# Per-head state products as 32x32 tiles, and the first and last channel mix in two parts

**Profile.** One profiled execution on the slowest core, in us unless ns is written; L12 is line 12 of the kernel. 1 busy time (PEld: TensorE's weight loads), 2 busy tenths in 40 slices (PEclk: granted clock), 3 DMA queues, 4 the chain that ended last, 5 costly groups with the idle time before them and its releaser, 6 DMA issues.

```text
span 346.8 us, 10332 instructions
## 1 busy us (share of the span) xinstructions
PE 325.5 (94%) x3861; PEld 312.9 (90%) x3861; DVE 302.0 (87%) x693; ACT 211.3 (61%) x418; POOL 161.3 (47%) x270
## 2 busy tenths in 40 slices
PE   0869999899999999999999999999999999999874
PEld 0759999899999999999999999999999999999864
DVE  3898997999899998989899898989999897898843
ACT  3675557567657657657757757656766657455352
POOL 4384463435627282644727183563736171414140
PEclk9999999999999999999999999999999999999999
DMA  7611010000101020200202020110000000000001
GB/s 259 221 30 28 9 32 2 33 2 10 54 3 62 2 62 2 62 3 2 62 3 62 2 61 2 22 43 32 3 4 30 2 32 2 33 2 32 33 0 60
DMA packets 11664, 12.15 MB, mean 35 GB/s; under 512 B 992, under 2 KB 11232, under 8 KB 11616
## 3 DMA queue, kind: packets, MB, share of 16 engines
q1 hardware_dynamic: 11328, 11.44, 10.4%
q10 hardware_dynamic: 288, 0.07, 0.1%
HBM read 7.31 MB, written 4.19 MB: 33 GB/s over the span
## 4 chain that ended last, share of the span: by engine, by line
PE 84%; DVE 8%; issue 3%; ACT 2%; POOL 1%; DMA 1%; DVEq 0%; ACTq 0%; POOLq 0%
PE bank L903 36%; PE bank L895 24%; PE bank L887 6%; PE bank L973 5%; PE bank L987 5%; PE bank L1000 4%; PE bank L963 2%; PE bank L1010 2%; DVE stats L524 1%; DMA x<-in_x 1%; DVE xrT L551 1%; DVE xk_lo L556 1%; DVE dT L535 1%; DVE xkT L544 1%; ACT xn L294 1%
## 5 line engine op out<-in xcount | busy, mean ns | idle before, releaser
L213 POOL TENSOR_TENSOR xr_lo<-xrT,xr_hi 128x512 fp32r<-128x512 f32 x32 | 54.3, 1697 | 95.0 <-ACT xr_hi L314 93.7
L294 ACT ACTIVATE xn<-x,shift,rstd 128x256 f32<-128x256 f32 x96 | 52.2, 593 | 12.7 <-POOL shift L209 12.7
L222 POOL TENSOR_TENSOR state_bd<-state,mask 128x256 f32<-128x256 f32 x31 | 27.8, 898 | 39.2 <-DVE state L620 37.2
L606 DVE TENSOR_TENSOR attn<-bank,decay 128x512 f32<-128x512 f32 x64 | 40.4, 677 | 1.0 <-PE bank L973 0.6
L895 PE MATMUL bank<-xk_hi,w_hi 128*128 128x256 f32 x128 | 38.3, 299 | 1.9 <-DVE xk_lo L556 1.9
L903 PE MATMUL bank<-w_hi,xr_hi 128*128 128x256 f32 x128 | 39.0, 305 | 0.5 <-POOL xr_lo L213 0.4
L524 DVE BATCH_NORM_STATS2 stats<-x 128x6 f32<-128x256 f32 x96 | 35.7, 413 | 4.2 <-DMA x<-in_x 4.0
L903 PE MATMUL bank<-w_hi,ka_hi 128*128 128x256 f32 x128 | 36.5, 285 | 2.8 <-DVE ka_lo L562 2.8
L887 PE MATMUL bank<-ident,xn 128*128 128x128 f32 x192 | 30.0, 280 | 9.7 <-ACT xn L294 9.7
L202 POOL TENSOR_TENSOR var_eps<-moments,eps 128x2 f32<-128x2 f32 x48 | 20.6, 428 | 38.3 <-DVE moments L528 38.1
L895 PE MATMUL bank<-xa_hi,w_hi 128*128 128x256 f32 x128 | 36.8, 287 | 0.0
(11 more groups left out here) (80 smaller groups left out, 1071.2 us busy)
## 6 DMA issues: line engine op xcount, KB each, us to landing
x<-in_x SPq DMA_DIRECT2D x16, 256.0 KB, 3.0
x_out<-y SPq DMA_DIRECT2D x16, 256.0 KB, 2.6
w_f<-in_w SPq DMA_DIRECT2D x7, 256.0 KB, 5.4
decay<-in_decay SPq DMA_DIRECT2D x1, 512.0 KB, 6.4
decq<-in_decq SPq DMA_DIRECT2D x1, 256.0 KB, 6.0
deck<-in_deck SPq DMA_DIRECT2D x1, 256.0 KB, 6.1
mask<-in_mask SPq DMA_DIRECT2D x1, 128.0 KB, 5.7
ident<-in_ident ACTq DMA_DIRECT2D x1, 64.0 KB, 2.6
```

The costliest lines, as they stand in the source:

```text
L213: pool.tensor_tensor(xr_lo[f][n % 2][:], xrT[f][n % 2][:], xr_hi[f][n % 2][:].bitcast(F32), ALU.subtract).then_inc(xr_lo_ready[f], 1)
L222: pool.tensor_tensor(state_bd[1 - c][:], state[c][:].unsqueeze(2).broadcast_to([P, G, HG, HD]), mask[:], ALU.mult).then_inc(state_bd_ready ...
L294: act.activation(xn[s][n % 2][:, t, :], x[n % len(x)][:, t, :], ACT.Identity, bias=shift[s][n % 2][:, t:t + 1], scale=rstd[s][n % 2][:, t: ...
L606: dve.tensor_tensor(attn[r][:], bank[B_SCORES[r]][:].rearrange("p (g c i) -> p g c i", g=G, c=TILES), decay[:, r, :, :].unsqueeze(2).broad ...
```

**Starting point.**

| | before |
|---|---|
| median of 3 runs | 348.6 us |
| the profiled execution: its time | 348.72 us |
| its span in the trace | 346.8 us |
| PE busy | 325.5 us (94%) |
| DVE busy | 302.0 us (87%) |
| ACT busy | 211.3 us (61%) |
| POOL busy | 161.3 us (47%) |
| granted TensorE clock | 1.00 throughout |

**Task.**

```python
x = x + 0.5 * ffn(layernorm(x))      # FFN1
x = x + retention(layernorm(x))      # RET
x = x + 0.5 * ffn(layernorm(x))      # FFN2, same weights as FFN1

def ffn(x):                          # channel mix; x_prev is the token before
    xr = mu_r * x + (1 - mu_r) * x_prev
    xk = mu_k * x + (1 - mu_k) * x_prev
    return sigmoid(xr @ W_r.T) * (square(relu(xk @ W_k.T)) @ W_v.T)

def step(S, q, k, v):                # one head of 8, 32 channels, one chunk
    o = ((q @ k.T) * decay) @ v + (q * decay_q) @ S
    S = decay_s * S + (k * decay_k).T @ v
    return S, o                      # the heads' o, side by side, @ Wo
```

**Patch.** 32x32 state products, and parts at both ends.

Retention: `spread_state`, `state_bd` and the mask go. `inter` reads the scaled 32x32 states directly, one matmul for each head and chunk, after both states of the block have been scaled. Heads of half g write partitions rotated by g quadrants, each half into a PSUM bank of its own, and the rows of `Wo` are permuted on the host to fit. `outer` does both chunks in one go, right behind the scores. For block 0's FFN1 and block 15's FFN2 the steps are done in two halves, with a semaphore of their own for the first half, and the last store is made in two parts.

```diff
-            def inter(c, n):
-                if c == 0:
-                    pe.wait_ge(q_ready, n + 1)
-                    pe.wait_ge(state_bd_ready[0], n)
...
-                else:
-                    pe.wait_ge(state_bd_ready[1], n + 1)
-                for g in range(G):
-                    mm = pe.matmul(halves(B_OT)[:, g, c * P:(c + 1) * P], state_bd[c][:, g, :, :].rearrange("p h e -> p (h e)"),
-                                   qT[:, g, c * P:(c + 1) * P], start=(c == 0 and g == 0), stop=(c == 1),
-                                   skip_group_check=True)
-                mm.then_inc(inter_done[c], 1)
+            def quadrant(g, r):
+                q = (r + g) % HG
+                return slice(q * HD, (q + 1) * HD)
+
+            def inter(n, first=False):
+                pe.wait_ge(q_ready, n + 1)
+                for c in range(TILES):
+                    pe.wait_ge(state_scaled[c], n + 1)
+                for c in range(TILES):
+                    for g in range(G):
+                        for r in range(HG):
+                            rows = slice(r * HD, (r + 1) * HD)
+                            mm = pe.matmul(bank[B_OT + g][quadrant(g, r), c * P:(c + 1) * P], state_dec[c][rows, g, :],
+                                           qT[rows, g, c * P:(c + 1) * P], start=(first and c == 0), stop=(not first and c == 1),
+                                           skip_group_check=True)
+                mm.then_inc(inter_done, 1)
...
-                            mm = pe.matmul(halves(B_OT)[r * HD:(r + 1) * HD, g, c * P:(c + 1) * P], vrow[:, c, cols],
-                                           attn[r][:, g, c, :], start=False, stop=(c == 0), skip_group_check=True)
+                            mm = pe.matmul(bank[B_OT + g][quadrant(g, r), c * P:(c + 1) * P], vrow[:, c, cols],
+                                           attn[r][:, g, c, :], start=(first and c == 0), stop=(not first and c == 1),
+                                           skip_group_check=True)
...
+            def hidden_in_parts(f, n, step):
+                g = min(step, 1)
+                pe.wait_ge(signal(xk_lo_ready, "xk_lo", f, g), count(n, g))
...
+                for m in range(2) if step == 0 else [step - 1]:
+                    b, cols = (B_HID_1[f] if m else B_HID[f]), slice(m * P, (m + 1) * P)
+                    for j, (wt, xt) in enumerate(((w_hi[W_K], hi), (w_lo[W_K], hi), (w_hi[W_K], lo))):
+                        mm = pe.matmul(halves(b)[:, m, :], wt[:, g, cols], xt[:, g, :], start=(g == 0 and j == 0), stop=(g == 1 and j == 2))
+                if step > 0:
+                    mm.then_inc(signal(hid_psum, "hid", f, step - 1), 1)
...
+    rows = np.concatenate([np.roll(np.arange(P).reshape(HG, HD), g, axis=0).reshape(-1) + g * P for g in range(G)])
```

The programs of the four engines are written in a new order, and the PSUM banks are dealt out anew. In the main loop (blocks of FFN1 from 6 on) TensorE's small-tile work now stands like this; the lines left out are 128x128 work and waits:

```diff
             for i in range(6, 16):
+                outer(i - 4)
...
+                inter(i - 4, first=True)
+                gate(FFN1, i - 2, 1)
+                intra(i - 4)
...
-                intra(i - 4)
-                outer(1, i - 4)
-                inter(1, i - 4)
...
                 scores(i - 3, 0, first=True)
                 scores(i - 3, 3)
                 scores(i - 3, 1)
                 scores(i - 3, 2, last=True)
...
-                inter(0, i - 3)
-                outer(0, i - 3)
```

More of the change, by code:

```diff
@@ L160, in split_low, with signal, count, span @@
             engine.tensor_tensor(w_lo[w][:], w_f32[w][:], w_hi[w][:].bitcast(F32), ALU.subtract).then_inc(w_lo_ready[w], 1)
+        half_done = {name: sem(f"half_{name}") for name in ("xnT", "d", "xk_hi", "xk_lo", "hid", "relu", "sq", "ka_hi", "ka_lo", "out", "gated", "xout")}
+        def signal(whole, name, f, part):
+            return half_done[name] if part == 0 else whole[f]
+        def count(n, part):
+            return n + 1 if part != 0 else 1 if n == 0 else 2
+        def span(part):
+            return slice(0, G) if part is None else slice(part, part + 1)
@@ new lines, in add_ffn @@
+        def add_ffn(engine, f, n, part=None):
+            s = span(part)
+            engine.wait_ge(signal(gated, "gated", f, part), count(n, part))
+            if f == FFN1:
+                engine.wait_ge(xout_ready[RET], max(n - 1, 0))
+                x, x_next = x0[n % len(x0)], x1[n % 2]
+            else:
+                engine.wait_ge(y_stored[n % 2], 16 * (n // 2))
+                x, x_next = x2[n % 2], y[n % 2]
+            engine.tensor_tensor(x_next[:, s, :], x[:, s, :], gatedx[f][0][:, s, :],
+                                 ALU.add).then_inc(signal(xout_ready, "xout", f, part), 1)
@@ L191, in _ @@
                     load_x(n + len(x0))
-                if n >= 4:
+                if 4 <= n < NB + 4 - 1:
                     store_y(n - 4)
+            for part in range(TILES):
+                store_y(NB - 1, part)
             for k in range(len(y)):
                 sp.wait_ge(y_stored[k], 16 * NB // 2)
+            sp.wait_ge(y_tail_stored, 16)
         @block.gpsimd
@@ L300, in evacuate_T, with xk_high @@
                 act.wait_ge(xr_ready[f], max(2 * (n - 1), 0))
[L301 to L307, removed]
+                act.activation(xnT[f][n % 2][:, s, 1:BT + 1], halves(B_T[f])[:, s, :],
+                               ACT.Copy).then_inc(signal(xnT_ready, "xnT", f, part), 1)
+                if n > 0 and part is None:
+                    halo(f, n)
+            def xk_high(f, n, part=None):
+                s = span(part)
+                act.wait_ge(xk_ready[f], 2 * n + (1 if part == 0 else 2))
                 act.wait_ge(hid_psum[f], max(n - 1, 0))
-                act.activation(xk_hi[f][n % 2][:], xkT[f][n % 2][:], ACT.Copy).then_inc(xk_hi_ready[f], 1)
+                act.activation(xk_hi[f][n % 2][:, s, :], xkT[f][n % 2][:, s, :],
+                               ACT.Copy).then_inc(signal(xk_hi_ready, "xk_hi", f, part), 1)
             def xr_high(f, n):
@@ L432, in _ @@
-            normalize(RET, 3, x1)
-            xk_high(FFN2, 1)
-            o_high(2)
-            xa_high(3)
-            for i in range(6, 16):
+            square_high(FFN1, 4)
+            normalize(RET, 3, x1)
+            evacuate_T(FFN2, 1)
+            square_act(FFN1, 4)
+            xa_high(3)
+            sigmoid(FFN2, 0)
+            o_high(2)
+            normalize(FFN1, 6, x0)
+            xk_high(FFN2, 1)
+            xk_high(FFN1, 5)
+            sigmoid(FFN1, 4)
+            xr_high(FFN2, 1)
@@ new lines, in _ @@
+            xr_high(FFN1, 5)
+            for i in range(7, 16):
+                evacuate_key(i - 4)
+                relu(FFN2, i - 6)
+                evacuate_T(FFN1, i - 1)
+                square_act(FFN2, i - 6)
+                square_high(FFN2, i - 6)
+                relu(FFN1, i - 2)
+                evacuate_value(i - 4)
+                normalize(FFN2, i - 5, x2)
+                square_high(FFN1, i - 2)
+                normalize(RET, i - 3, x1)
+                evacuate_T(FFN2, i - 5)
+                square_act(FFN1, i - 2)
+                xa_high(i - 3)
+                sigmoid(FFN2, i - 6)
+                o_high(i - 4)
@@ L749, in _ @@
+            for i in range(6, 16):
                 layer_stats(FFN1, i, x0)
+                square_low(dve, FFN2, i - 6)
                 mask_scores(1, i - 4)
                 mask_scores(2, i - 4)
+                update_state(0, i - 4)
                 mask_scores(3, i - 4)
+                scale_state(1, i - 4)
+                mask_scores(0, i - 4)
+                difference(FFN1, i - 1)
                 difference(FFN2, i - 5)
-                mask_scores(0, i - 4)
+                xa_low(i - 3)
+                mix_k(FFN1, i - 1)
@@ L1020, in retention_out, with ffn_out_in_parts @@
                     mm.then_inc(y_psum, 1)
+            def hidden_in_parts(f, n, step):
+                g = min(step, 1)
+                pe.wait_ge(signal(xk_lo_ready, "xk_lo", f, g), count(n, g))
+                if step == 0:
+                    weight_split(n, W_K)
+                hi, lo = xk_hi[f][n % 2], xk_lo[f][n % 2]
+                for m in range(2) if step == 0 else [step - 1]:
[4 more added lines that the diff above has]
+                    mm.then_inc(signal(hid_psum, "hid", f, step - 1), 1)
+            def ffn_out_in_parts(f, n, step):
+                g = min(step, 1)
+                pe.wait_ge(signal(ka_lo_ready, "ka_lo", f, g), count(n, g))
+                if step == 0:
+                    weight_split(n, W_V)
+                hi, lo = ka_hi[f][0], ka_lo[f][0]
+                for c in range(TILES) if step == 0 else [step - 1]:
+                    b, cols = (B_OUT_1[f] if c else B_OUT[f]), slice(c * P, (c + 1) * P)
+                    for j, (xt, wt) in enumerate(((hi, w_hi[W_V]), (hi, w_lo[W_V]), (lo, w_hi[W_V]))):
+                        mm = pe.matmul(halves(b)[:, c, :], xt[:, g, cols], wt[:, g, :], start=(g == 0 and j == 0), stop=(g == 1 and j == 2))
+                if step > 0:
```

(227 more changed lines are left out.)

1126 lines of the change are left out of this document (498 added, 628 removed).

**Outcome.** The kernel now needs 1.5% less time.

| | before | after |
|---|---|---|
| median | 348.58 us | 342.74 us (342.39 to 345.54, 4 runs) |
| span of the profiled execution | 346.8 us | 340.6 us |
| one round of the main loop, first scores to first scores | 19.74 us | 19.40 us |
| start of the first scores in the span | 34.0 us | 34.3 us |
| from the last block's scores to the end of the span | 29.3 us | 26.5 us |

The ratio is 0.9849, 95% interval 0.9817 to 0.9880: 5.8 us less. The rows on the scores split the 6.2 us between the two spans: 0.3 us lost up to the first scores, 3.8 us gained between the first and the last scores, 2.7 us gained behind them. Of the 3.8 us, ten rounds of the main loop give 3.4 us and the rounds ahead of and behind them 0.4 us together. (The round was read from the starts of the scores; it is the same nine times running in either trace.)

The account below looks back on a forecast made before the run. The prediction took TensorE to bound the main loop, busy 238.8 of 240 us. It summed 348.6 - 4.4 (loop) - 3.4 (2.4 tail, 1 head) = 340.8 us, range 335.5 to 346.5.

Parts of the forecast that it names:

- the 0.34 us a round that was forecast: Main loop: 0.44 us off a block from `inter`, less 0.1 us charged for switching; 5.4 us over 16 blocks.
- Eight 32x32 tiles run at once, so `inter` costs 0.44 us instead of 0.88.: Main loop, `inter`: 32 issues on eight tiles take 32 x 0.11 / 8 = 0.44 us a block, before 0.88 us.
- The strongest way to end slower: Main loop: four tiles at once, `inter` 1.0 us, switch 0.3 us, stalls 0.3 us a round; 351 us; slower 0.09.
- Switching costs the same as before, plus 0.1 us.: Main loop, TensorE: three returns to the full array before and after, one more shape change; 0.1 us charged a block.
- The gain holds over 16 blocks, and new stalls take 1 us back.: Main loop: net 0.34 us a block, 5.4 us over 16 blocks, less 1 us for new stalls: 4.4 us.
- VectorE's work in the loop stays the same, and GpSimd's freed work is worth nothing.: Main loop: VectorE, 92% busy, leaves room for a round 2% shorter; GpSimd's freed spreading of states gains nothing by itself.
- Halving the steps saves 2.4 us at the end.: Kernel's tail: halved steps overlap with their neighbours, 0.3 us each over some eight steps, 2.4 us.
- The start gains 1 us.: Kernel's head: halved steps overlap with their neighbours; 1 us gained, where VectorE takes on extra splits.

**Why the prediction was right, and where a step of it was not.**

The main cause of the 5.8 us is less work and less switching on TensorE in the main loop, as predicted. From 60 to 300 us it was busy 238.8 of 240 us before and 239.6 after, and one round went from 19.74 to 19.40 us; the small-tile work with what its returns to the full array cost went from 3.97 to 3.66 us of it. (A return is the first group of 128x128 matmuls behind small-tile work, which takes longer than the same group elsewhere.) That is the 0.34 us a round that was forecast. From the first to the last scores it makes 3.8 of the spans' 6.2 us. The other gain, 2.7 us, lies at the end; the start lost 0.3 us.

- *Eight 32x32 tiles run at once, so `inter` costs 0.44 us instead of 0.88.* Shown. With both halves put back on the same four tiles and nothing else changed, `inter` took 1.01 us instead of 0.60, the round 19.82 us, and the kernel 349.95 us: that alone undid the whole gain. The 0.60 us are 0.44 us of work, by the rhythm of the issues, and 0.16 us that are left over, which are put down to entering the tile shape. The strongest way to end slower was said to be "only four tiles at once, 1.0 us": its term was exact, its condition did not hold. Its sum was wrong besides: 1.0 + 0.3 + 0.3 us in place of 0.88 us is 0.72 us a round more, which over the sixteen blocks that the forecast counted gives 356.7 us and not 351.
- *Switching costs the same as before, plus 0.1 us.* The sum held, the split was wrong. The number of returns to the full array was counted rightly, three and three, but the 32x32 `inter` has an entry and a return that the full-array `inter` did not have, and joining `outer` to the scores saved as much. With `inter` on the full array again, in the new order (its four products read the identity in place of the states, so the state's share of the output was left out), the round was 19.55 us: the new order alone is worth 0.19 us of the 0.34 us, and the tiles by themselves 0.15 us, not 0.44. With `outer` moved away from the scores, and with it one return more, the round was 19.61 us, 0.21 us longer: 0.15 us of it at the new return, the rest behind `intra`, where its cause is open. So more than half of the loop's gain comes from where the small-tile work stands, not from the tiles. That the two wrong halves gave just 0.34 us was luck.
- *The gain holds over 16 blocks, and new stalls take 1 us back.* Two errors that met. Only ten rounds ran at the main loop's pace, and they gave 3.4 us; those ahead of and behind them gave 0.4 us together, where the forecast had 2.0 us for them. The stalls did not come: TensorE was idle 0.4 us of 240, against 1.2 us before. So 5.4 us less 1 us was forecast, and 3.8 us came.
- *VectorE's work in the loop stays the same, and GpSimd's freed work is worth nothing.* VectorE's grew by 3.7 us in 240, to 93% busy, and no step of VectorE stands in a round's chain of waits. GpSimd lost 26 us of work there, and its work was on no chain of waits of one round; this was read from the trace and not tested alone.
- *Halving the steps saves 2.4 us at the end.* This term was too large: with the last FFN2 in whole steps the stretch from the last scores to the end grew by 1.4 us, from 26.54 to 27.98 us. The forecast gave 0.3 us to each of eight steps. But between the hidden and the output product nearly nothing was saved (2.1 us in parts, 2.2 us whole), since the output product waited for the sigmoid there. The other 1.3 us of the end's 2.7 us stand when the parts are taken out: before, 10.9 us passed from the start of the last scores to the statistics behind the last retention block, after it 9.6 us, and 9.6 us with the last FFN2 in whole steps. What is left for them is the new order of the last blocks, together with the new `inter`; that it would pay there was not foreseen, and which step of it pays was not tested.
- *The start gains 1 us.* This is the step that failed in sign. The first scores came at 34.3 us instead of 34.0, and that execution was a good one: four other kernels of the experiments, the same up to there, reached them at 34.3, 35.2, 35.5 and 36.2 us. The parts do help: with the first FFN1 in whole steps retention's first transposes came 1.5 us later, 0.3 to 0.5 us of it the clock's. But they came at 26.75 us with the parts, and at 25.87 us before the change. The chains of waits show where the time went, though no run tests it alone. VectorE's steps ahead of the first hidden product ran beside weight splits that GpSimd now makes from 10.5 to 13.5 us, and took 1.7 us longer (3.47 us for four that took 1.75), so that this product started at 14.14 us instead of 12.78. The output product had made up all of it but 0.2 us (18.01 us instead of 17.84). Then its second half stood behind twelve matmuls of other steps, and VectorE waited for it. Last, TensorE's idle time before the transposes was 3.1 us, where before it had never been over 1.6 us past the first transposes of the kernel:

```profile
25.87 0.66 PE L887 MATMUL bank<-ident,xn 128*128 128x128 f32 x4 [1.37 <-ACT xn L294]
```

The 3.1 us were followed by a fall of the granted clock to half, 1.2 GHz, for 3.4 us: twelve matmuls took 2.56 us instead of 1.38. In all six profiles that have this idle stretch (3.1 to 3.4 us) the clock fell so, and with it filled by 22 filler matmuls the clock stayed full and the kernel took 342.17 us, 0.6 us less, which is within the spread of the runs.

The predicted 340.8 us is 1.9 us under the measured 342.74 us. Against the 6.2 us of the spans, the forecast 7.8 us had 0.6 us too much for the loop (4.4 us against 3.8 us between the first and the last scores) and 1.0 us too much for the two ends (3.4 us against 2.7 - 0.3 = 2.4 us); the other 0.4 us is the difference between the spans of two executions and the medians.

The Trainium skill, "TensorEngine Tiling (Array Packing)", section Key Properties, says that a change of tiling mode drains TensorE. The traces agree that a change costs time: in every round read above, the group that brings back the full array takes 0.15 to 0.2 us more than the same group elsewhere, and with `outer` moved so that one more such group arose, each round was 0.21 us longer.

**What to carry to other kernels.**

When TensorE is the bound, count its changes of tile shape as work: a return costs 0.15 to 0.2 us here, so small-tile products belong side by side in the program, and that was worth a little more than the smaller tiles (0.19 against 0.15 us a round). Small tiles pay when the products stand on different row and column tiles at once; on the same four tiles the 32x32 form lost to the full array (19.82 against 19.55 us a round in the same order). At the start and end of a kernel, ask which engine the chain waits for before adding work to it or beside it, and look at TensorE's clock after each idle stretch that a new order opens.

**What the runs showed of the hardware.**

Eight 32x32 tiles, two in each row group and two in each column group, ran products of 128 fp32 columns at once: 32 issues came in bursts of eight about 0.11 us apart. Four row tiles wrote different partition quadrants of one PSUM bank in the same burst.

TensorE's rate at the start differs between executions of kernels that are the same up to there. In the execution with the filler, and in the one with the last FFN2 in whole steps, matmuls of 256 columns began 0.21 us apart until 17.4 and 17.8 us; in the profile after the change they began 0.12 us apart from 14.4 us on. The first hidden product's twelve matmuls took 2.94 us with the filler, 415 to 457 ns for one, and 279 to 305 ns for one after the change. The windows view gives the clock as 1.00 in that stretch all the same, and for the first fillers too, eight of which took 2.06 us in either kernel: there the rhythm of the issues is the better witness. The kernel after the change had one run at 345.54 us among three within 0.4 us; its clock averaged 0.990 against 0.994 or 0.995 of the others.

VectorE's operations stretch while GpSimd works. In the kernel after the change two `xrT` of the same shape took 2.24 us from the start of the first to the end of the second at 11.5 us, and 0.87 us at 17.9 us (timeline of VectorE):

```profile
11.51 2.24 DVE L630 SCALAR_TENSOR_TENSOR xrT<-dT,mu,xnT 128x256 f32<-128x256 f32 x2
...
17.88 0.87 DVE L630 SCALAR_TENSOR_TENSOR xrT<-dT,mu,xnT 128x256 f32<-128x256 f32 x2
```

GpSimd split weights from 10.5 to 13.5 us and had no work from 14 to 20 us (timeline of GpSimd):

```profile
10.47 1.58 POOL L164 CAST w_hi<-w_f 128x512 fp32r<-128x512 f32 x2 [0.32 <-DMA w_f<-in_w]
12.02 1.45 POOL L168 TENSOR_TENSOR w_lo<-w_f,w_hi 128x512 fp32r<-128x512 f32 x1
```

The Trainium skill, "GPSIMD Engine Reference", section Specifications, says that the two engines share their SBUF interfaces, with contention for VectorE's instructions that read two SBUF inputs. These rows agree. The DMA engines were busy at 11.5 us as well, so they could be the cause instead; the kernel before speaks against it. Its `xrT` took 0.87 us for two while the DMA engines were fully busy (share 1.06) and GpSimd was idle (timeline of VectorE, and windows view of the kernel before):

```profile
11.25 0.87 DVE L551 SCALAR_TENSOR_TENSOR xrT<-dT,mu,xnT 128x256 f32<-128x256 f32 x2
...
11.33:12.12 0.79, 0.79 (x6) 0.79 (x5) 0.79 (x3) 0.76 (x2) 0.00 (x0) 1.00 1.06 360
```
